# A state-space layer and a routed LoRA layer: another order of work in the first group's prologue and in the last head

### What is the reference?

```python
# 128 sequences, 64 heads, 1024 positions; mask = position < length
Cs = Cc * (exp(dtA) - 1) / A                       # coefficients, 64 states a head
K = 2 * einsum('hn,hnl->hl', Cs, exp(dtA * l)).real
y = (causal convolution of x * mask with K) + x * mask * D
y = y * mask
base = y @ W_base.T + b_base                       # 1024 x 1024
logits = y @ W_router.T                            # 8 experts
rw = softmax of the two largest logits             # w: 0 elsewhere
hw = (y @ A.T) * w                                 # 8 x 16 columns
out = x + base + (hw @ B) * 2
```

### What was edited?

For the first group only: the four products of powers with coefficients move from VectorE to ScalarE (`first_mults`) and are done between the steps of head 0's states; the powers come earlier; ScalarE's copies of the weights come after head 0's states and are mixed with the steps of head 1; the masks are one operation instead of eight; the second low part of head 0's states is made on VectorE; the angle steps, sines and cosines of group 1 go behind the masks of head 1. TensorE does head 1's input product ahead of head 0's linear products. The tables of every group go from `comb` to `tab` without the DRAM tensor, in two transfers a head. In the last head six linear matmuls stand before the wait for `hwt_lo` instead of behind LoRA's second segment. `taps_table`, `imaginary_table` and `own_power` are the old `tables` cut in three.

```diff
@@ -314,22 +312,17 @@
             def load_xt(h, j):
                 sp.dma_start(xt_slot[:, j % 2, :, :], xt[h, :, :, :]).then_inc(xt_loaded[j % 2], 16)
 
-            def load_tab(h, j):
-                sp.dma_start(tab[:, j, 0:TROW - 1], tab_source(h)).then_inc(tab_loaded[j], 16)
+            def load_tab(j):
+                odd, pair = j % 2, j // 2
+                for half in range(2):
+                    sp.dma_start(tab[N * half:N * (half + 1), j, 0:TROW - 1],
+                                 comb[N * odd:N * (odd + 1), half, pair, 0:TROW - 1]).then_inc(tab_loaded[j], 16)
 
             def load_toep(h, j):
                 sp.dma_start(toep[:, j, :, :].bitcast(F32), toeplitz_source(h)).then_inc(toep_loaded[j], 16)
 
             def load_unit(u):
                 sp.dma_start(unit_words(u), w_all[:, u, :]).then_inc(unit_in[u], 16)
-
-            def store_tables(g):
-                sp.wait_ge(comb_ready, g + 1)
-                for odd in range(2):
-                    for half in range(2):
-                        dst = bass.AP(tab_dram, (g * UNROLL + odd) * (P * TROW) + half * N * TROW,
-                                      [[TROW, N], [2 * P * TROW, GP], [1, TROW - 1]])
-                        sp.dma_start(dst, comb[N * odd:N * (odd + 1), half, :, 0:TROW - 1]).then_inc(tab_stored, 16)
 
             def store_k(g):
                 sp.wait_ge(k_ready, 2 * g + 2)
...
@@ -447,19 +438,21 @@
 
             decay_argument(0)
             low_f(pool, 0, 0)
-            low_states(pool, 0, 1)
             low_f(pool, 1, 1)
-            pool.wait_ge(bias_in, 16)
-            add_bias(0, 0, 16)
             low_states(pool, 1, 0)
 
             def head(i, j, t=None):
-                if j == 0 and t is not None:
+                first = isinstance(i, int) and i == 0
+                if j == 0 and t is not None and not first:
                     decay_argument(t + 1)
                 if i_left(i, 1):
                     low_states(pool, i + 1, 1)
                 if i_left(i, 2):
                     low_f(pool, i + 2, j + 2)
+                if first:
+                    decay_argument(1)
+                    pool.wait_ge(bias_in, 16)
+                    add_bias(0, 0, 16)
                 if i_left(i, 1):
                     low_y(pool, i + 1, j + 1, 1)
                     loads = 16 * (H // UNROLL) if t is None else 16 * t + 16 + 16 * ((j + 1) // UNROLL)
...
@@ -550,70 +545,84 @@
                 c = slice(half * HALF, (half + 1) * HALF)
                 act.activation(y_hi[:, j % 2, c, :], ym[:, c, :], ACT.Copy).then_inc(y_hi_ready, 1)
 
+            def first_mults(of_re, of_im):
+
+                for dst, half, q in ((term_a, 0, of_re), (term_b, 1, of_im)):
+                    for pair in range(GP):
+                        act.activation(dst[:, pair, :], comb[:, half, pair, 0:NPOS], ACT.Copy,
+                                       scale=cur[:, q, pair:pair + 1]).then_inc(mults_ready, 1)
+
             act.wait_ge(const_ready, 1)
             preload(ACT.Exp)
             split_u(0, 0, 16)
-            weight_high(0)
-            weight_high(1)
             group_decay(0)
             preload(ACT.Sin)
             group_sincos(0)
+
+            re_rows, im_rows = comb[0:N, 0, 0, :], comb[0:N, 1, 0, :]
+            act.wait_ge(powers_ready, 2)
+            act.activation(tab[0:N, 0, 0:NPOS], re_rows[:, 0:NPOS], ACT.Copy).then_inc(early_tab, 1)
+            act.activation(tab[N:P, 0, 0:P], im_rows[:, 0:P], ACT.Copy).then_inc(early_tab, 1)
             act.wait_ge(half_angle, 1)
             act.activation(small[4][:, 0:HP], small[2][:, 0:HP], ACT.Sin, scale=0.5).then_inc(half_sin, 1)
             act.activation(small[5][:, 0:HP], small[3][:, 0:HP], ACT.Sin, scale=-0.5,
                            bias=half_pi[:]).then_inc(half_sin, 1)
-
-            re_rows, im_rows = comb[0:N, 0, 0, :], comb[0:N, 1, 0, :]
-            act.wait_ge(powers_ready, 2)
-            act.activation(tab[0:N, 0, 0:NPOS], re_rows[:, 0:NPOS], ACT.Copy).then_inc(early_tab, 1)
-            act.activation(tab[N:P, 0, 0:P], im_rows[:, 0:P], ACT.Copy).then_inc(early_tab, 1)
+            split_g(0)
             act.activation(tab[N:P, 0, LAM_RE:LAM_RE + 1], re_rows[:, P:NPOS], ACT.Copy).then_inc(early_tab, 1)
             act.activation(tab[0:N, 0, LAM_IM:LAM_IM + 1], im_rows[:, P:NPOS], ACT.Copy).then_inc(early_tab, 1)
             act.activation(tab[N:P, 0, LAM_IM:LAM_IM + 1], im_rows[:, P:NPOS], ACT.Copy,
                            scale=-1.0).then_inc(early_tab, 1)
-            split_g(0)
-            weight_high(2)
+            preload(ACT.Exp)
             act.wait_ge(early_tab, 5)
             first_state(0)
             cross_terms(0, 0, 1)
-            weight_high(3)
+            act.wait_ge(cur_whole, 1)
+            first_mults(2, 3)
             cross_terms(0, 0, 2)
             split_state(0, 0)
-            for c in range(3, NV):
-                cross_terms(0, 0, c)
-                if c == 4:
-                    act.wait_ge(tab_chain, TAB_STEPS - 1)
-                    for half in range(2):
-                        act.activation(tab[half * N:(half + 1) * N, 0, FCOL:FCOL + NPOS],
-                                       comb[0:N, half, 0, FCOL:FCOL + NPOS], ACT.Copy).then_inc(tab_loaded[0], 8)
-                    act.wait_ge(tab_loaded[0], 16)
-                    split_f(0)
+            act.wait_ge(tab_chain, 2)
+            first_mults(3, 4)
+            cross_terms(0, 0, 3)
+            cross_terms(0, 0, 4)
+            act.wait_ge(tab_chain, 4)
+            for half in range(2):
+                act.activation(tab[half * N:(half + 1) * N, 0, FCOL:FCOL + NPOS],
+                               comb[0:N, half, 0, FCOL:FCOL + NPOS], ACT.Copy).then_inc(tab_loaded[0], 16)
+            act.wait_ge(tab_loaded[0], 32)
+            split_f(0)
+            cross_terms(0, 0, 5)
+            cross_terms(0, 0, 6)
             split_state(0, 1)
-            preload(ACT.Exp)
+            split_u(1, 1, 16)
+            weight_high(0)
+            act.wait_ge(tab_loaded[1], 32)
+            split_g(1)
+            split_f(1)
+            weight_high(1)
+            weight_high(2)
+            split_y(0, 0, 0)
+            split_y(0, 0, 1)
+            weight_high(3)
+            first_state(1)
+            for c in range(1, 3):
+                cross_terms(1, 1, c)
+                weight_high(HALF + 2 * c - 2)
+                weight_high(HALF + 2 * c - 1)
+            split_state(1, 0)
+            act.wait_ge(b2_in, 16)
+            act.activation(b2_hi[:], b2_words[:], ACT.Copy, scale=SCALING).then_inc(b2_hi_ready, 1)
             act.wait_ge(const_ready, 7)
             act.activation(parity_r[:], parity[:], ACT.Copy).then_inc(parity_ready, 1)
-            split_u(1, 1, 16)
-            for u in range(HALF, HALF + 2):
-                weight_high(u)
-            split_y(0, 0, 0)
-            split_y(0, 0, 1)
-            act.wait_ge(tab_loaded[1], 16)
-            split_g(1)
-            split_f(1)
-            for u in range(HALF + 2, NC):
-                weight_high(u)
-            act.wait_ge(b2_in, 16)
-            act.activation(b2_hi[:], b2_words[:], ACT.Copy, scale=SCALING).then_inc(b2_hi_ready, 1)
-            early_states(1, 1)
             split_u(2, 2, 32)
-            act.wait_ge(tab_loaded[2], 16)
+            act.wait_ge(tab_loaded[2], 32)
             split_g(2)
             split_f(2)
 
             def head(i, j, t=None):
                 if i_left(i, 1):
                     late_states(i + 1, j + 1)
-                if j == 0 and t is not None:
+                first = isinstance(i, int) and i == 0
+                if j == 0 and t is not None and not first:
                     preload(ACT.Sin)
                     group_sincos(t + 1)
                     preload(ACT.Exp)
...
@@ -626,6 +635,10 @@
                 if i_left(i, 1):
                     split_y(i + 1, j + 1, 0)
                     split_y(i + 1, j + 1, 1)
+                if first:
+                    preload(ACT.Sin)
+                    group_sincos(1)
+                    preload(ACT.Exp)
                 act.wait_ge(hw_turned, i + 1)
                 act.activation(hwt_hi[:], ps_h[:, 0:P], ACT.Copy).then_inc(hwt_hi_ready, 1)
                 if i_left(i, 2):
...
@@ -845,18 +861,17 @@
                     magnitude(quot, angle).then_inc(half_angle, 1)
                     dve.wait_ge(half_angle, 1)
                     split_u(0, 0)
-                    powers(dve, 0)
                 elif n == 7:
                     tt(inv, mag, mag, ALU.mult, 1)
                 elif n == 8:
                     tt(em1, a_im, a_im, ALU.mult, 1)
                 elif n == 9:
                     tt(inv, inv, em1, ALU.add, 0)
+                    split_g(0)
                 elif n == 10:
                     settle(1)
                     link(dve.reciprocal(inv, inv))
             stt(em1, ki[:, 0:HP].bitcast(F32), -1.0, s[7], ALU.add, ALU.add, 0)
```

(130 more changed lines are left out.)

### What did one profiled run look like?

The page is one execution under the profiler, slowest core; times in us unless marked ns, Lnnn a source line. Parts: engine busy times, 40 slices in busy tenths (PEclk is TensorE's granted clock), DMA queues, the critical chain, the costliest instruction groups (busy, mean ns, idle before and its releaser), DMA issues.

```text
span 1215.7 us, 22609 instructions
## 1 busy us (share of the span) xinstructions
PE 1187.7 (98%) x6568; PEld 1144.5 (94%) x6568; DVE 793.8 (65%) x2401; ACT 646.4 (53%) x1556; POOL 541.4 (45%) x517
## 2 busy tenths in 40 slices
PE   5799999999999999999999999999999999999998
PEld 4689999999999999999999999999999999999998
DVE  7876666666666666666666666666666666666563
ACT  5654655555464654655455464654655455464450
POOL 1363633535354353534535354353534536354331
PEclk8799999999999999999999999999999999999999
DMA  7333333423323333333423323332332423323310
GB/s 255 126 97 104 119 100 103 135 84 119 121 80 119 121 99 100 121 101 99 136 89 112 121 87 112 121 103 96 123 105 92 138 91 108 121 92 107 122 40 35
DMA packets 65861, 132.27 MB, mean 109 GB/s; under 512 B 6576, under 2 KB 40112, under 8 KB 65840
## 3 DMA queue, kind: packets, MB, share of 16 engines
q1 hardware_dynamic: 65840, 132.01, 33.9%
HBM read 89.82 MB, written 42.17 MB: 109 GB/s over the span
## 4 chain that ended last, share of the span: by engine, by line
PE 94%; DVE 3%; ACT 1%; DMA 1%; issue 0%; SPq 0%; DVEq 0%
PE ps_base L1000 66%; PE ps_base L1012 7%; PE ps_y L986 7%; PE ps_y L993 6%; PE ps_u L976 6%; DVE w_lo L740 1%; DMA w_words<-in_w_all_dram 1%; PE ps_h L1007 1%; PE ps_h L968 1%; DVE u_lo L745 0%; DVE state L766 0%; ACT ps_y L530 0%; DVE small L669 0%; ACT ps_y L529 0%; ACT y_hi L551 0%
## 5 line engine op out<-in xcount | busy, mean ns | idle before, releaser
L1000 PE MATMUL ps_base<-w_hi,y_hi 128*128 128x384 f32 x1512 | 521.7, 345 | 0.0
L1000 PE MATMUL ps_base<-w_lo,y_hi 128*128 128x384 f32 x1512 | 511.9, 339 | 0.0
L1000 PE MATMUL ps_base<-w_hi,y_lo 128*128 128x384 f32 x1512 | 511.3, 338 | 0.0
L292 POOL TENSOR_TENSOR s_lo<-state,s_hi 128x512 fp32r<-128x512 f32 x127 | 164.3, 1294 | 282.7 <-ACT s_hi L535 280.4
L1000 PEld LDWEIGHTS ps_base<-w_hi,y_hi 128*128 128x128 f32 x1512 | 284.0, 188 | 4.6
L1000 PEld LDWEIGHTS ps_base<-w_lo,y_hi 128*128 128x128 f32 x1512 | 284.2, 188 | 0.0
L1000 PEld LDWEIGHTS ps_base<-w_hi,y_lo 128*128 128x128 f32 x1512 | 284.2, 188 | 0.0
L298 POOL TENSOR_TENSOR y_lo<-ym,y_hi 128x512 fp32r<-128x512 f32 x63 | 84.8, 1347 | 315.9 <-ACT y_hi L551 315.9
L766 DVE TENSOR_TENSOR state<-state,ps_y 128x128 f32<-128x128 f32 x384 | 110.3, 287 | 148.2 <-ACT ps_y L530 146.2
L529 ACT ACTIVATE ps_y<-state,tab 64x128 f32<-64x128 f32 x384 | 139.7, 364 | 104.5 <-DVE state L766 100.8
L551 ACT ACTIVATE y_hi<-ym 128x512 fp32r<-128x512 f32 x128 | 78.8, 633 | 147.2 <-DVE ym L771 147.2
(11 more groups left out here) (150 smaller groups left out, 1622.4 us busy)
## 6 DMA issues: line engine op xcount, KB each, us to landing
xt_slot<-in_xt_dram SPq DMA_DIRECT2D x64, 512.0 KB, 3.8
slots<-in_x_dram SPq DMA_DIRECT2D x64, 512.0 KB, 3.5
out_dram<-slots SPq DMA_DIRECT2D x63, 512.0 KB, 2.9
tab_dram<-comb SPq DMA_DIRECT2D x64, 129.5 KB, 2.5
toep<-k_dram SPq DMA_DIRECT2D x64, 128.0 KB, 3.2
tab<-tab_dram SPq DMA_DIRECT2D x63, 129.5 KB, 3.3
w_words<-in_w_all_dram SPq DMA_DIRECT2D x8, 580.0 KB, 9.7
b_words<-in_b_dram SPq DMA_DIRECT2D x1, 512.0 KB, 14.0
```

The costliest lines, as they stand in the source:

```text
L292: engine.tensor_tensor(s_lo[:, a:b, :], state[:, a:b, :], s_hi[:, a:b, :].bitcast(F32), ALU.subtract).then_inc(s_lo_ready, 1)
L1000: mm = pe.matmul(ps_base[s][:, 0:SEG[s + 1] - SEG[s]], y[:, j % 2, c, :], w[:, c, SEG[s]:SEG[s + 1]], start=(c == 0 and n == 0), stop=(c = ...
```

### How fast was the old version?

| what | before |
|---|---|
| time, median of 3 runs | 1217.25 us (1216.73 to 1217.49) |
| the profiled execution: its time, its span | 1217.46 us, 1215.7 us |
| TensorE matmul busy | 1187.7 us, 98% of the span |
| VectorE, ScalarE, GpSimd busy | 793.8, 646.4, 541.4 us |
| TensorE busy in 30 to 40, 40 to 50, 50 to 60, 60 to 70 us | 5.37, 10.00, 6.76, 7.89 us |
| its granted clock in the same stretches | 0.60, 0.72, 0.96, 0.87 |
| TensorE busy in 1200 to 1216 us | 11.90 us |

### Did it help?

New time over old: 1.0054, so slower.

The changed kernel took 1223.85 us (median of 6 runs, 1223.16 to 1224.54) against 1217.26 us for the kernel before in the same rounds: a ratio of 1.0054, 95% interval 1.0043 to 1.0064. It is slower by 6.6 us, inside the forecast range and somewhat more than the forecast 1221.3 us. The profiled execution took 1223.39 us with a span of 1221.7 us, 6.0 us more than the span before.

The account below looks back on a forecast made before the run. TensorE was taken to set the time from about 70 us to the last head, so only first and last head count: 2.6 (LoRA later) + 2.2 (slow matmuls) - 0.7 (end) = 4.1 us slower, 1221.3 us, range 1217.3 to 1224.5.

Parts of the forecast that it names:

- What bounds the kernel: From about 70 us to the last head TensorE is never idle and sets the time; the change leaves its work alone.
- An earlier convolution: Head 1's states are whole about 2.5 us earlier, so its convolution starts near 56.1 us instead of 58.62.
- The new chain up to LoRA: From the start of head 1's convolution to head 0's LoRA products: 13.2 us, where it was 8.0.
- loads and sines: On ScalarE, before it copies the turned hw: two table loads (1.28 us each) with sine and cosine between, 3.6 us.
- LoRA's start: Head 0's LoRA products start near 69.3 us, not 66.66: 2.6 us lost.
- The clock behind the wait: TensorE idles some 8 us before head 0's LoRA products; slow matmuls behind that add 2.2 us.
- The end: In the last head six matmuls (1.05 us) fill the wait between the last transpose and 1209.86 us: 0.7 us won.
- The sum: Over first and last head: 2.6 + 2.2 - 0.7 = 4.1 us slower.
- The other side: VectorE's splits hardly wait, head 1's states end near 50 us, the chain near 64.5, time 1215.5 us; no own chance given.

### Why was the prediction right, and where its sizes were off?

**The main cause of the loss** is the place that the change gave to the making of group 1's angles, sines and cosines. VectorE's nine angle steps stand behind the masks of head 1 and ahead of the subtraction that gives LoRA of head 0 its last operand. TensorE waits 12.08 us for that subtraction, and it waited 1.96 before. With only this part put back in its old places the kernel took 1216.57 us instead of 1223.85; with only this part of the change made to the kernel before, it took 1226.94 us instead of 1217.28. The weight order, the tables from SBUF to SBUF (132.3 MB moved by DMA before, 123.8 after), the coefficients on ScalarE and the order of the last head do no harm that these runs can tell; they were tried together and not one by one.

**What bounds the kernel.** The prediction said that TensorE is never idle behind 70 us and that only the first and the last head count. That was right: from head 1's linear products to the last transpose both kernels take 1139.2 us, and TensorE is busy all the time.

**An earlier convolution.** It said that head 1's convolution would start 2.5 us earlier; it started 4.49 us earlier (54.13 against 58.62). The term was too small because the prediction put one moved operation at nothing: GpSimd's bias addition of head 0, which ran under five of VectorE's weight splits and stretched them to 8.67 us, is gone from there, and two splits take 2.64 us now. With this addition back ahead of the first head, the convolution of the changed kernel started at 56.26 us, 2.13 us later and close to the forecast 56.1. Three other splits took 5.00 us, with GpSimd's low part of the states (1.67 us) under them; three now take 4.0. What that part is worth was not tried alone.

**The new chain up to LoRA.** It said 13.2 us from the convolution to LoRA, with ScalarE as the engine that sets it (y, sine table, sines and cosines, exponential table, copy of hw). It took 17.3 us. The forecast of the direction was right, and this is the step that failed: the 3.6 us for "loads and sines" assumed that the angles would be ready when ScalarE came to them. They were not. ScalarE waited 4.21 us for them behind its first table load, and loads and sines took 8.2 us. VectorE's nine steps took 8.75 us, and the same nine had taken 3.8 us for the first group (7.26 to 11.04). With ScalarE's copy of the turned hw put ahead of the table loads, it was done at 62.8 us and LoRA still started only at 69.69, so all but 1.78 us of the delay is VectorE's. With GpSimd's two bias additions taken from under the steps, these took 4.7 us, so 4.05 of the 8.75 us are these additions' doing. One of the two is the addition of head 0 that had left the weight splits. The prediction costed the angle steps with VectorE's own rows, gave the bias additions no price, and did not ask which operations of the two engines would now run at the same time.

**LoRA's start.** The two errors work against each other, 2.0 us earlier and 4.1 us later: 71.47 us, against the forecast 69.3. That the time still came near the forecast is in part luck: with the error of the chain alone, the forecast would have been off by 4.1 us, to 1225.4 us, above its range.

**The clock behind the wait.** It said that some 8 us of idle time would cost 2.2 us of slow matmuls. The idle time was 12.08 us and its price 1.54 us (4.49 against 2.95 us from LoRA to head 1's linear products). With transposes that nobody reads in the wait, the clock stayed at full speed and the time was 1.9 us lower, 1221.96 us, of which 1.5 us shows in the span. The Trainium skill, "TensorE: Matmul & The Clock Gate", section "What's actually happening", says that the slow clock is the default and that activity releases it; the traces agree, with a granted clock of 0.56 over the idle stretch and 1.00 over the same stretch once it was filled.

**The end.** It said 0.7 us won. VectorE's last sum does end 0.97 us sooner behind the last transpose, but the last stores, now issued one right behind the other, take 0.6 us longer to land after it: 0.33 us won. That these stores hold each other up is read from the two traces and was not tried alone.

**The sum.** Forecast 2.6 + 2.2 - 0.7 = 4.1 us; measured 4.8 (LoRA, 71.47 - 66.66) + 1.5 - 0.3 = 6.0 us in the spans, and 6.6 us in the medians.

**The other side.** The prediction's strongest way to a faster kernel was that VectorE would get through its splits sooner. Head 1's convolution did start 2 us sooner than forecast, and it did not help, since the moved steps stood behind it. What it is worth shows with group 1's making back in its old places and TensorE kept at full clock: 1214.55 us, 2.9 us under the kernel before. Without those transposes LoRA starts 2.58 us earlier than before, but 2.06 us go to the clock, and 1216.57 us is not clear of the kernel before (interval 0.9984 to 1.0004).

### What carries over to other kernels?

Before moving work of one engine to a place where it "has time", follow each engine's program from that place to the next thing that the limiting engine waits for: all that stands ahead of it in the program is now in the chain, whoever needs it. Cost the moved operations with what the other engines will run beside them, not with their own rows alone. And a gain ahead of a wait is worth only what the wait leaves of it: where TensorE idles for some us, look at the granted clock behind it before the gain is counted.

### What did the runs show of the hardware?

Short VectorE operations on SBUF tiles that started under a long GpSimd operation ended only just behind it. With group 1's making back in its old places, the 128x64 subtraction of two SBUF tiles took 2.35 us instead of 0.28 and ended 0.14 us behind GpSimd's 128x1024 addition. In the changed kernel a 128x258 operation on one tensor took 2.32 us instead of 0.30 and ended 0.15 us behind it. The 128x64 reduction right behind that subtraction, beside no GpSimd operation, kept its 0.22 us; and a copy and a reduction that read PSUM took 0.16 and 0.15 us although GpSimd's low part of the states (54.34 to 56.22 us) ran beside them. Where the two met under the weight splits, GpSimd paid as well: its bias addition took 3.46 to 3.51 us there, and 2.37 to 2.55 elsewhere. The Trainium skill, "SBUF — State Buffer", section "SBUF: two separate sides", calls the port pair that VectorE and GpSimd share an exclusive lock for VectorE operations with two SBUF inputs (against a GpSimd operation that reads SBUF) or in a two-port mode: the first to start holds it for a whole instruction and the other fully blocks. The rows of the two stretched operations agree: they are not slowed by a factor, they end with the other's end.

In these runs the half clock did not end sooner when the work behind the wait began sooner. In the changed kernel, with LoRA at 71.47 us head 1's linear products started 4.49 us later, with ScalarE's copy of hw put ahead of the table loads and LoRA at 69.69 us, 5.40 us later; so of 1.78 us won in front only 0.87 arrived. With group 1's making back in its old places, idle times of 3.24 and 1.90 us with one transpose between them went with a slow clock behind them as well (5.01 us for the same products), and with transposes in both the products took 2.94 us.
